# One GNN layer on one core: who makes the residual e of LayerNorm's output, where small values lie, and at which tile splitting begins

### Which function is being tuned?

```python
h = jnp.maximum(_layernorm(x, axis=-1), 0.0)              # x: 8192 x 128
x = x + (1.0 - ALPHA) * (adj @ h) + ALPHA * L0_gnn_h      # adj: 8192 x 8192, ALPHA = 0.1, all float32
```

### What does the change do?

GpSimd now makes e of groups 0 to 6 as h2 - h1, once h2 is there, and scales it; VectorE still makes e of group 7. Three small LayerNorm values move from SBUF to a free part of the bank `small`, and one product is formed from another pair of them. Splitting begins at chunk 11 (tile 40) and no longer at chunk 12 (tile 43); chunk 11 is one of those (POOLED) of which GpSimd writes two leading tiles and VectorE two trailing tiles. The first unit comes in four DMAs of one tile.

```diff
-FIRST = 12
+FIRST = 11
...
-        mean2 = sb("mean2", [P, TILES_G])
-        within = sb("within", [P, TILES_G])
-        rough = sb("rough", [P, TILES_G])
-        square = sb("square", [P, TILES_G])
+        lever = sb("lever", [P, TILES_G])
+        mean2, within, rough = [small[:, 3 * P + n * TILES_G:3 * P + (n + 1) * TILES_G] for n in range(3)]
...
             def load_unit(i, u):
                 at = u % RING * TILES_U
+                if isinstance(i, int) and i == 0 and u == 0:
+                    for t in range(TILES_U - 1):
+                        sp.dma_start(adj_sb[:, t, :], adj_t[0, 0, :, t, :]).then_inc(first_loaded[t], 16)
+                    sp.dma_start(adj_sb[:, TILES_U - 1, :],
+                                 adj_t[0, 0, :, TILES_U - 1, :]).then_inc(adj_loaded[0], 16)
+                    return
...
             def scaled_cross_h(g):
-                pool.wait_ge(e_ready, g + 1)
                 part = group_of(e_sb, g)
+                if g < GROUPS - 1:
+                    pool.wait_ge(h2_ready, g + 1)
+                    nc.gpsimd.tensor_tensor(part, group_of(h2_sb, g).bitcast(F32), group_of(h1_sb, g).bitcast(F32),
+                                            ALU.subtract).then_inc(e_ready, 1)
+                    pool.wait_ge(e_ready, g + 1)
+                else:
+                    pool.wait_ge(e_last, 1)
                 nc.gpsimd.tensor_scalar(part, part.bitcast(F32), HALF, 1.0, ALU.mult, ALU.mult).then_inc(h_split, 1)
...
-            for g in range(GROUPS):
+            landed(0, FIRST)
+            for g in range(GROUPS - 1):
                 scaled_cross_h(g)
-            if FIRST in POOLED:
-                landed(0, FIRST)
-                leading_part(FIRST)
+            leading_part(FIRST)
+            scaled_cross_h(GROUPS - 1)
...
             def early_products(k0, k1):
                 for k in range(k0, k1):
+                    if k < TILES_U:
+                        pe.wait_ge(first_loaded[k] if k < TILES_U - 1 else adj_loaded[0], 16)
...
-            pe.wait_ge(adj_loaded[0], 16)
             early_products(0, TILES_U // 2)
...
-                nc.vector.tensor_tensor(square[:, k0:k1], rough[:, k0:k1], rough[:, k0:k1],
+                nc.vector.tensor_tensor(lever[:, k0:k1], rough[:, k0:k1], var[:, k0:k1],
...
-                nc.vector.scalar_tensor_tensor(error[:, k0:k1], square[:, k0:k1], -0.5 * (1.0 - ALPHA) ** -2, var[:, k0:k1],
+                nc.vector.scalar_tensor_tensor(error[:, k0:k1], lever[:, k0:k1], -0.5 * (1.0 - ALPHA) ** -2, rough[:, k0:k1],
...
             for g in range(1, GROUPS):
                 inverse(g, g + 1)
                 if g < GROUPS - 1:
                     sums(g + 2)
+                    variance(g + 2)
                 trailing_h(g - 1)
                 if g < GROUPS - 1:
-                    variance(g + 2)
-                cross_h(g - 1)
+                    variance_sum(g + 2)
             trailing_h(GROUPS - 1)
-            cross_h(GROUPS - 1)
+            cross_h()
```

More of the change, by code:

```diff
@@ L176, in gnn_layer @@
         x_loaded = [sem(f"x_loaded{g}") for g in range(GROUPS)]
+        first_loaded = [sem(f"first_loaded{t}") for t in range(TILES_U - 1)]
         adj_loaded = [sem(f"adj_loaded{j}") for j in range(RING)]
@@ L190, in gnn_layer @@
         h1_ready = sem("h1_ready")
+        h2_ready = sem("h2_ready")
         e_ready = sem("e_ready")
+        e_last = sem("e_last")
         h_split = sem("h_split")
@@ L379, in warm @@
                 for _ in range(count):
-                    nc.tensor.matmul(small[:, 0:P], identity[:, :], identity[:, :], start=True, stop=True)
+                    nc.tensor.matmul(large[:, 0:P], identity[:, :], identity[:, :], start=True, stop=True)
             pe.wait_ge(identity_ready, 1)
@@ L506, in variance, with variance_sum @@
                                                ALU.mult, ALU.mult).then_inc(ln_step, 1)
+            def variance_sum(n, k0=0, k1=TILES_G):
                 dve.wait_ge(ln_step, n * STEPS + 2)
@@ L545, in trailing_h, with cross_h @@
                 nc.vector.scalar_tensor_tensor(group_of(h2_sb, g), group_of(h1_sb, g).bitcast(F32), -HALF,
-                                               unsplit_of(g), ALU.mult, ALU.add)
-            def cross_h(g):
+                                               unsplit_of(g), ALU.mult, ALU.add).then_inc(h2_ready, 1)
+            def cross_h():
+                g = GROUPS - 1
                 nc.vector.scalar_tensor_tensor(group_of(e_sb, g), group_of(h1_sb, g).bitcast(F32), -(HALF + 1.0),
-                                               unsplit_of(g), ALU.mult, ALU.add).then_inc(e_ready, 1)
+                                               unsplit_of(g), ALU.mult, ALU.add).then_inc(e_last, 1)
             def add_large(i):
@@ L594, in _ @@
             variance(0, 0, BT)
+            variance_sum(0, 0, BT)
             statistics(0, BT)
@@ L600, in _ @@
             variance(1, BT, TILES_G)
+            variance_sum(1, BT, TILES_G)
             inverse(0, 1, BT, TILES_G)
@@ L605, in _ @@
             variance(2)
+            variance_sum(2)
             for g in range(1, GROUPS):
```

### Where does the old version spend its time?

How to read it: one execution, slowest core, us unless ns; L and a number is a source line. 1 busy time by engine, 2 the same in 40 slices (tenths; PEclk the granted TensorE clock), 3 DMA queues, 4 the chain that set the end, 5 groups by cost and what they waited for, 6 DMA issues and landing times.

```text
span 758.9 us, 11614 instructions
## 1 busy us (share of the span) xinstructions
PE 752.5 (99%) x2968; PEld 552.0 (73%) x2968; DVE 736.0 (97%) x764; ACT 729.5 (96%) x634; POOL 682.8 (90%) x382
## 2 busy tenths in 40 slices
PE   8999999999999999999999999999999999999998
PEld 5547777777777777777777777777777777777776
DVE  5989999999999999999999999999999999999998
ACT  3899999999999999999999999999999999999995
POOL 0149999999999999999999999999999999999996
PEclk9999999999999999999999999999999999999999
DMA  8999999999999999999999999999999999999990
GB/s 355 419 420 421 345 418 354 399 389 361 418 344 423 369 380 400 340 423 354 396 413 348 399 351 422 374 371 407 344 424 355 406 391 353 419 341 409 395 365 25
DMA packets 45225, 285.33 MB, mean 376 GB/s; under 512 B 5152, under 2 KB 5152, under 8 KB 12448
## 3 DMA queue, kind: packets, MB, share of 16 engines
q1 hardware_dynamic: 45072, 285.23, 95.2%
q10 hardware_dynamic: 144, 0.00, 0.0%
HBM read 281.02 MB, written 4.19 MB: 376 GB/s over the span
## 4 chain that ended last, share of the span: by engine, by line
PE 98%; DMA 1%; SPq 0%; DVE 0%; issue 0%; DVEq 0%
PE large L354 25%; PE small L373 25%; PE small L364 25%; PE large L347 17%; PE large L338 4%; DMA room<-x_t 1%; PE lead L330 1%; SPq L220 0%; DVE room L563 0%; SPq L216 0%; SPq L238 0%; SPq L237 0%; DVEq L562 0%
## 5 line engine op out<-in xcount | busy, mean ns | idle before, releaser
L299 POOL TENSOR_TENSOR a_sb<-adj_sb,a_sb 128x1024 fp32r<-128x1024 f32 (+1 forms) x276 | 575.9, 2102 | 20.2 <-PE small L373 12.3
L580 DVE SCALAR_TENSOR_TENSOR d_sb<-lead,adj_sb 128x1536 fp32r<-128x1536 f32 x276 | 483.9, 1753 | 3.7 <-ACT lead L465 3.7
L465 ACT ACTIVATE lead<-adj_sb 128x1536 fp32r<-128x1536 f32 x276 | 396.6, 1437 | 4.6 <-DVE a_sb L588 4.5
L470 ACT ACTIVATE a_sb<-adj_sb 128x1536 fp32r<-128x1536 f32 (+1 forms) x276 | 341.9, 1239 | 0.0
L354 PE MATMUL large<-d_sb,e_sb 128*128 128x512 f32 x828 | 298.0, 468 | 0.0
L373 PE MATMUL small<-a_sb,h_sb 128*128 128x512 f32 x828 | 234.3, 391 | 0.0
L364 PE MATMUL small<-a_sb,h_sb 128*128 128x512 f32 x828 | 234.0, 391 | 0.0
L588 DVE TENSOR_TENSOR a_sb<-adj_sb,lead 128x512 fp32r<-128x512 f32 (+1 forms) x276 | 228.1, 826 | 0.0
L354 PEld LDWEIGHTS large<-d_sb,e_sb 128*128 128x128 f32 x828 | 155.6, 188 | 96.7 <-issue 74.1
L373 PEld LDWEIGHTS small<-a_sb,h_sb 128*128 128x128 f32 x828 | 155.4, 188 | 34.7 <-issue 0.4
L364 PEld LDWEIGHTS small<-a_sb,h_sb 128*128 128x128 f32 x828 | 155.4, 188 | 34.6
(11 more groups left out here) (31 smaller groups left out, 89.4 us busy)
## 6 DMA issues: line engine op xcount, KB each, us to landing
adj_sb<-adj_t SPq DMA_DIRECT2D x256, 1024.0 KB, 7.2
room<-x_t SPq DMA_DIRECT2D x18, 256.0 KB, 7.4
room<-h_t SPq DMA_DIRECT2D x16, 256.0 KB, 6.4
out_t<-room SPq DMA_DIRECT2D x16, 256.0 KB, 7.1
room<-x_t SPq DMA_DIRECT2D x7, 512.0 KB, 13.4
touch<-adj_t ACTq DMA_DIRECT2D x1, 2.0 KB, 3.2
```

Source lines behind the costliest of these rows:

```text
L299: nc.gpsimd.tensor_tensor(a2_sb[:, c % SLOTS, t0:WIDE, :], adj_of(c, t0), a1_sb[:, c % PARTS, t0:WIDE, :].bitcast(F32), ALU.subtract).then ...
L465: nc.scalar.activation(lead_of(c), adj_of(c), ACT.Copy, scale=BELOW).then_inc(lead_ready, 1)
L470: nc.scalar.activation(a1_sb[:, c % PARTS, t0:WIDE, :], adj_of(c, t0), ACT.Copy, scale=BELOW).then_inc(a1_ready, 1)
L580: nc.vector.scalar_tensor_tensor(d_sb[:, c % SLOTS, 0:WIDE, :], lead_of(c).bitcast(F32), 1.0 + 1.0 / HALF, adj_of(c), ALU.mult, ALU.subtra ...
```

### How long did it take before?

| | |
|---|---|
| median of 3 runs | 760.63 us (760.49 to 760.69) |
| the profiled execution's own time | 760.67 us |
| its span in the profile | 758.9 us |
| PE (TensorE) busy | 752.5 us, 99% |
| DVE (VectorE) busy | 736.0 us, 97% |
| ACT (ScalarE) busy | 729.5 us, 96% |
| POOL (GpSimd) busy | 682.8 us, 90% |
| DMA | 285.33 MB, mean 376 GB/s |
| granted TensorE clock | 0.999 |

### What did the forecast say?

The prediction took TensorE, busy 99% of the span, to bound the kernel. Its sum was 760.6 + 1.3 (chunk split earlier) - 0.6 (head) = 761.3 us, with a range of 759.3 to 762.9 us.

### What happened to the run time?

Change in run time: +2.7%.

The changed kernel takes 781.32 us (median of 6 runs, 780.51 to 781.69) where the kernel before takes 760.59 us: ratio 1.0273, 95% interval 1.0262 to 1.0284, so 20.7 us slower. The forecast was 761.3 us.

The account below looks back on a forecast made before the run.

Parts of the forecast that it names:

- What bounds: Whole kernel: TensorE, busy 99% of the span, sets the time; a change counts only by moving its work or making it wait.
- GpSimd has room for e: GpSimd's taking over e of groups 0 to 6: it has room for this; no term in the sum.
- another microsecond for GpSimd holding up VectorE: GpSimd's e of group 6 and leading part of chunk 11 may delay VectorE's h2 and e of group 7; outside the sum.
- The chunk that is split earlier: Chunk 11, tiles 40 to 42: 0.5 us gain if everything arrives in time, but d comes late; 1.3 us lost.
- The head: Kernel start: four smaller DMAs ahead of x of group 2; between no gain and 1 us, taken as 0.6 us.
- the strongest way to the other side: x lands 1 us earlier, LayerNorm's last group follows, the chunk's 0.5 us is kept; ends at 759.2 us.

### Why was the prediction wrong?

**What bounds.** The forecast said that TensorE bounds the kernel and that a change counts only by its work or its waits. That held: the 20.7 us are waits of TensorE before 71 us and slow products up to 77 us. In the profile of the changed kernel TensorE is idle for 17.3 us more than before (23.7 in place of 6.4 us of the span) and busy for 3.4 us more (755.9 in place of 752.5), and from 100 us on it is busy without a break up to 700 us, as before.

**"GpSimd has room for e": the step that failed.** The forecast entered the move of e to GpSimd at nothing, and gave at most another microsecond for GpSimd holding up VectorE. The idle time was there in the kernel before, 37.5 us of the first 45:

```profile
POOL e_sb L277 <- DVE e_sb L550: 37.5, 6, 18.2
```

But the diff also moves a wait, `landed(0, FIRST)` for the DMA of chunk 11's tiles, from behind the loop over the groups, where it was skipped as long as splitting began at chunk 12, to ahead of it. GpSimd works its instructions in the order of the program, so the room lay before the wait and the work behind it. The unit landed at 43.7 us. Seven e's, six of 1.8 to 2.1 us and one of 3.1 us, each with its scaling of 0.8 to 1.6 us, then ran back to back until 67.4 us. TensorE, which had done its last float32 tile at 50.6 us, needed the sixth of them, e of group 5, and had it at 64.2 us. That is the main cause of the measured outcome: with that one wait moved behind the e's, and nothing else changed, the kernel took 763.62 us in place of 781.32, 17.7 of the 20.7 us. The wait alone is not the cost: with the wait in front and e made by VectorE, so that GpSimd only scales, the kernel took 765.06 us. The wait and the e's behind it make the loss together. The Trainium skill, "PSUM — Partial Sum Buffer", section "Engine vs sequencer instructions", has the rule: the queues of ScalarE, VectorE and GpSimd are strict FIFO; this trace agrees, as GpSimd sat idle for 42.3 us and began the e of group 0 at 43.75 us, though VectorE had begun h2 of that group at 17.50 us and been done with it by 18.5 us.

**The chunk that is split earlier: right in kind, too small.** The forecast said that d comes late for tile 40 and put a net loss of 1.3 us on it. Without the early wait the kernel took 763.62 us when it splits from tile 40 and 760.72 us when it splits from tile 43: 2.9 us. This term was sized too small. The forecast had d of chunk 11 ready at 52.1 us; it came at 52.8 us, because VectorE's e of group 7 took 1.81 us and not 1.08 beside GpSimd's work, a delay that the forecast had named and kept out of its sum, and TensorE stood still for 2.25 us. d of chunk 12 came at 55.6 us where the forecast had 54.9 us, and TensorE ended chunk 12 at 58.9 us where the forecast had 57.0. In that profiled run part of this was the clock: six groups of products took 5.95 us, where six at 0.70 us take 4.2. But the runs of this kernel in which the mean clock was 1.000 took 763.12 and 763.51 us, those at 0.998 took 763.62 to 763.94 us. So the clock, which the forecast left out, is worth some 0.3 us here, an estimate from these five runs. The rest of the 2.9 us goes with the late d's; how it divides between the two chunks is not shown.

**The head: 0.6 us that did not come.** The forecast hoped that four small DMAs would let x of group 2 land earlier. In the changed kernel TensorE turned group 2 at 14.26 us where it was 14.45 us. But over all five profiled kernels with the four small loads the time of it lies between 13.88 and 14.69 us, and the one with 14.69 us, which splits from tile 43 without the early wait, takes the time before (ratio 1.0000). From 5 to 10 us the DMAs moved 306 GB/s in the changed kernel and 397 GB/s with the one large load.

**The sum.** 0.1 us (e on GpSimd, values in PSUM, tile by tile load), 2.9 us (splitting at tile 40), 17.7 us (the early wait) make the 20.7 us. Within the 17.7 us the profiles tell waiting and slow products roughly apart: with the early wait moved away TensorE is idle for 15.2 us less (8.5 in place of 23.7 us) and busy for 2.6 us less (753.3 in place of 755.9). The chain that sets the end in the changed kernel says the same. It lies on GpSimd from 43.75 to 70.86 us, so TensorE's slow products before that did not lengthen it, and behind it four groups of three products and one plain tile took 6.56 us, at most 2.9 us more than at full clock. A run that kept TensorE busy with products of the identity through the long stop took 781.38 us, as without them; its clock fell in the next stop, so what the slow products cost was not measured by a run of its own.

**The range.** 759.3 to 762.9 us came from the size of the terms that had been thought of, and its lower end even lay 0.1 us above the 759.2 us that the forecast itself gave as the strongest way to the other side. A wait of 42 us ahead of work that feeds the saturated engine was in the diff and in none of the terms.

### What carries over to other kernels?

An engine's idle time is room only for instructions that its queue reaches in that time: when work moves to an engine, read its new program from the top, and ask of each wait when it is met and what stands behind it. A prefetch for the next stage, with its wait, belongs behind the last work of this stage. When the next stage is moved forward on a saturated engine, work out when its first operands are ready before counting what is saved, and allow some tenths of a microsecond or more for products at a lower clock, which followed a stop in some runs and not in others.

### What did the runs show of the hardware?

- After a stop of TensorE the granted clock fell in some runs and stayed up in others. In the profiled run of the kernel with the wait moved, after 2.25 us without products, it was 0.50 from 54 to 56 us, and groups of three products took up to 1.28 us where 0.70 is usual. In the profiled run with the early wait and e made by VectorE, stops of 2.79 and 1.73 us left it at 1.00. The first group behind each of these stops took 0.93 and 0.94 us at that clock, so a first group of that length is no sign of a lower one. The Trainium skill, "TensorE: Matmul & The Clock Gate", section "What's actually happening", says that the throttled clock is the default and that activity lifts it; the changed kernel agrees, with 0.50 at 53 us, after 2.4 us without products, and 1.00 at 77 us, after six microseconds of them.
- Filling the longest stop did not keep the clock up through the next one, of 3.1 us (0.95 from 64 to 66 us, 0.50 from 66 us on).
- GpSimd and VectorE lengthen each other's SBUF work, also where GpSimd's operation has one input only: VectorE's h2 and GpSimd's scaling of 128x896 values, begun 0.01 us apart in the kernel with the wait moved, took 1.09 and 1.88 us, and the scaling takes 0.94 us when alone. The second is near the sum of both, 2.03 us. The other way round, h2 begun at 44.34 us in the changed kernel, while GpSimd's first e ran until 45.56 us, took 2.17 us in place of 1.09. The Trainium skill, "SBUF — State Buffer", section "SBUF: two separate sides", calls the port pair that they share an exclusive lock, held for a whole instruction by whichever starts first, where VectorE's instruction has two SBUF inputs, as h2 has, and GpSimd's reads SBUF; these numbers agree with it.

The first two instructions of that last point, from the timeline of the kernel with the wait moved:

```profile
44.39 1.09 DVE L562 SCALAR_TENSOR_TENSOR h_sb<-h_sb,early_h 128x896 fp32r<-128x896 f32 x1 [0.68 <-ACT h_sb L449]
44.40 1.88 POOL L290 TENSOR_SCALAR e_sb<-e_sb 128x896 fp32r<-128x896 f32 x1
```
